# Key halves summed on VectorE before the ones product in latent attention, and empty bf16 products at three places around score attention

## The edit

For the groups q = 1 to 12, VectorE adds the two key halves of E into ES (which lies in the memory of HN), and TensorE multiplies ES by ones with one product where it had two that accumulate. The new `key_sums(q)` stands in VectorE's order behind `context` at odd n. ScalarE's normalisation of the first half of the tokens, which writes HN, waits for group 12's products. Beside this, 8 empty products follow the last product of the latent stage, 6 follow `lora_turned(0)`, and before the router's transposes 32 stand in place of 16, released by the second half's `neg` (its row maxima) where it was `es` (its exponentials, two tiles).

```diff
@@ latent_attention
+                ES = HN[:, :, :].rearrange("p (a b) s -> p a b s", a=2)
+                SUMMED = range(1, 13)
@@ TensorE, values(q)
-                            for part in range(3):
+                            for part in range(2 if q in SUMMED else 3):
                                 o = PS[:, XY, part * S:part * S + S] if part < 2 else PS[:, DEN, 0:S]
                                 for kt in range(2):
                                     for i in range(4):
                                         left = CTN[:, 2 * j + kt, 32 * part:32 * part + 32] if part < 2 else ones1[:, 0:32]
                                         m = pe.matmul(o[32 * i:32 * i + 32, :], left, E[:, (2 * q + i // 2) % 4, i % 2, kt, :],
                                                       start=kt == 0, stop=kt == 1, skip_group_check=True)
+                            if q in SUMMED:
+                                pe.wait_ge(s["es"], 2 * (q - SUMMED[0]) + 2)
+                                for i in range(4):
+                                    m = pe.matmul(PS[32 * i:32 * i + 32, DEN, 0:S], ones1[:, 0:32], ES[:, i // 2, i % 2, :],
+                                                  start=True, stop=True, skip_group_check=True)
                             m.then_inc(s["pv"], 1)
...
                         m.then_inc(s["nx_mr"], 1)
+                        warm(pe, WARM["split"], bank=3)
@@ ScalarE
-                            if 26 <= n < 26 + TT:
-                                if n == 26:
+                            if 0 <= n - 2 * SUMMED[-1] - 2 < TT:
+                                if n == 2 * SUMMED[-1] + 2:
+                                    act.wait_ge(s["pv"], SUMMED[-1] + 1)
                                     act.wait_ge(s["ln_nb"], 2)
                                     act.wait_ge(s["mk"], NT)
-                                t = n - 26
+                                t = n - 2 * SUMMED[-1] - 2
@@ VectorE
+                        def key_sums(q):
+                            v.wait_ge(s["ex"], 2 * q + 2)
+                            if q == SUMMED[0]:
+                                v.wait_ge(s["mk"], NT)
+                            else:
+                                v.wait_ge(s["pv"], q)
+                            for n in range(2 * q, 2 * q + 2):
+                                v.tensor_tensor(ES[:, n % 2], E[:, n % 4, :, 0, :], E[:, n % 4, :, 1, :], ALU.add).then_inc(s["es"], 1)
...
                             if n % 2 and n >= 3:
                                 context((n - 3) // 2)
+                            if n % 2 and n // 2 in SUMMED:
+                                key_sums(n // 2)
@@ mid, TensorE
                         lora_turned(0)
+                        warm(pe, WARM["steps"], bank=MR[1])
                         pe.wait_ge(s[1]["t1_lo"], KC)
                         mid_router(1)
...
                         pe.wait_ge(s[0]["res"], TT)
-                        pe.wait_ge(s[1]["es"], 2)
-                        warm(pe, WARM["mid"], bank=BASE[0])
+                        pe.wait_ge(s[1]["neg"], 1)
+                        warm(pe, 2 * WARM["mid"], bank=BASE[0])
                         transposes(0, s[0]["n3"], s[0]["t3_done"], BASE[0])
```

More of the change, by code:

```diff
@@ L1958, in latent_attention @@
             with Phase() as ph:
-                s = ph.sem(STATS + "nx nx_t nx_hi nx_lo nx_mr ln_nb mk_in mkf mkg mk ln_norm tr_done tr_hi tr_lo sel_z sel kb_hi kb_lo qp q_hi q_lo sc mxd m_hi m_lo mt mt_c "
+                s = ph.sem(STATS + "es nx nx_t nx_hi nx_lo nx_mr ln_nb mk_in mkf mkg mk ln_norm tr_done tr_hi tr_lo sel_z sel kb_hi kb_lo qp q_hi q_lo sc mxd m_hi m_lo mt mt_c "
                            "st ex pv rec ctx c_hi c_lo proj res")
```

## The program it belongs to

```python
# latent attention (_L1_xattn_ref)
scores = jnp.einsum('bhsr,bhlr->bhsl', q_r, k_r)
attn = jax.nn.softmax(scores, axis=-1)
ctx_c = jnp.einsum('bhsl,bld->bhsd', attn, kv_rope)
...
# low-rank feed-forward (_L1_ffn_ref): sigmoid router, top 8 of 64, base + gated low-rank product
out = base + SCALING * lora_out
...
# score attention (_L2_xattn_ref): its output is the softmax itself
scores = jnp.einsum('bsh,bth->bst', qp, kp) * scaling
scores = scores * qc_score
return jax.nn.softmax(scores, axis=-1)
```

## The kernel as it stood

| | |
|---|---|
| median of 3 runs | 1128.38 us (1126.38 to 1134.92) |
| profiled execution, its own time | 1119.47 us |
| its span | 1117.5 us |
| PE busy | 1004.8 us (90%) |
| DVE busy | 715.8 us (64%) |
| ACT busy | 483.4 us (43%) |
| mean granted TensorE clock | 0.951 |

### One profiled run, no edit

The page is one execution under the profiler, slowest core; times in us unless marked ns, Lnnn a source line. Parts: engine busy times, 40 slices in busy tenths (PEclk is TensorE's granted clock), DMA queues, the critical chain, the costliest instruction groups (busy, mean ns, idle before and its releaser), DMA issues. The chain is left out here.

```text
span 1117.5 us, 23219 instructions
## 1 busy us (share of the span) xinstructions
PE 1004.8 (90%) x9278; PEld 821.0 (73%) x9278; DVE 715.8 (64%) x1737; ACT 483.4 (43%) x863; POOL 194.9 (17%) x167
## 2 busy tenths in 40 slices
PE   9979889879998899989899999885798899989998
PEld 5747677757787687878778887674696777778787
DVE  1567778867776675666666666657645677654644
ACT  1447777713334434435243333344342334334443
POOL 4100000020001132444330000033101000133342
PEclk9999999979999999999999999967798999899999
DMA  9500000000001122323000000010100000132232
GB/s 335 198 2 3 2 1 3 2 1 2 2 3 44 55 86 83 105 94 100 8 2 2 2 2 2 1 39 1 38 1 1 3 3 18 35 96 83 93 108 71
DMA packets 17706, 48.27 MB, mean 43 GB/s; under 512 B 3072, under 2 KB 5248, under 8 KB 17472
## 3 DMA queue, kind: packets, MB, share of 16 engines
q1 hardware_dynamic: 17600, 46.80, 12.9%
HBM read 45.61 MB, written 1.05 MB: 42 GB/s over the span
## 5 line engine op out<-in xcount | busy, mean ns | idle before, releaser
L1669 POOL TENSOR_TENSOR p_WML<-p_raw,p_WMH 128x768 fp32r<-128x768 f32 x56 | 103.7, 1852 | 155.5 <-ACT p_WMH L1786 150.0
L1822 ACT ACTIVATE p_AHI<-p_A 128x512 fp32r<-128x512 f32 x62 | 39.1, 631 | 142.0 <-DVE p_A L1909 142.0
L1349 ACT ACTIVATE p_E<-PS 128x768 f32<-128x768 f32 x64 | 51.6, 807 | 86.7 <-PE PS L1206 86.5
L1909 DVE TENSOR_TENSOR p_A<-p_A,PS 128x512 f32<-128x512 f32 x62 | 42.6, 687 | 62.0 <-PE PS L1717 61.1
L1913 DVE TENSOR_TENSOR p_ALO<-p_A,p_AHI 128x512 fp32r<-128x512 f32 x62 | 52.1, 841 | 44.0 <-ACT p_AHI L1822 44.0
L1453 DVE TENSOR_REDUCE p_mx<-PS 128x2 f32<-128x512 f32 x64 | 44.0, 688 | 53.6 <-PE PS L1170 53.4
L745 PE MATMUL PS<-p_FT,p_PTS 128*128 128x128 f32 x512 | 63.8, 278 | 12.0 <-DVE XNS L935 10.7
L745 PEld LDWEIGHTS PS<-p_FT,p_PTS 128*128 128x128 f32 x512 | 60.0, 192 | 17.3 <-DVE p_PTS L976 15.9
L83 PE MATMUL PS<-p_WMH,p_AHI 128*128 128x256 f32 x224 | 62.9, 281 | 1.6 <-DVE p_ALO L1913 1.4
L85 PE MATMUL PS<-p_WMH,p_ALO 128*128 128x256 f32 x224 | 62.6, 279 | 0.0
L84 PE MATMUL PS<-p_WML,p_AHI 128*128 128x256 f32 x224 | 62.6, 279 | 0.0
(11 more groups left out here) (523 smaller groups left out, 3269.9 us busy)
## 6 DMA issues: line engine op xcount, KB each, us to landing
p_raw<-in_moe SPq DMA_DIRECT2D x56, 448.0 KB, 3.3
p_fr<-in_fold SPq DMA_DIRECT2D x16, 480.0 KB, 4.6
p_raw<-in_wpack SPq DMA_DIRECT2D x8, 416.0 KB, 5.8
p_early_raw<-in_moe SPq DMA_DIRECT2D x6, 448.0 KB, 3.3
CP<-in_consts SPq DMA_DIRECT2D x1, 1725.0 KB, 9.1
XS<-in_x SPq DMA_DIRECT2D x1, 1024.0 KB, 14.4
W2R<-in_ffn SPq DMA_DIRECT2D x4, 256.0 KB, 3.4
p_W3R<-in_ffn SPq DMA_DIRECT2D x4, 256.0 KB, 3.3
```

The source lines that it names most:

```text
L1349: act.activation(E[:, n % 4], PS[:, ST:ST + 2, 0:384], ACT.Exp, scale=scale).then_inc(s["ex"], 1)
L1669: g.tensor_tensor(WML[:, n % RING, :], raw[:, i % RAW, 0:SEL], WMH[:, n % RING, 0:SEL].bitcast(F32), ALU.subtract).then_inc(s["w_lo"], 1)
L1909: v.tensor_tensor(A[:, b, :], A[:, b, :], PS[:, GS_BANK, :], ALU.mult).then_inc(s["ag"], 1)
```

## Expected

The prediction took TensorE to bound the latent attention loop, with VectorE beginning to pace it after the change. Its terms, 3 + 4 + 0 with 1 us more, made about 8 us less: 1120.5 us, range 1110 to 1129.

## Timing with the edit

The kernel now needs 0.69% less time.

The changed kernel takes 1118.84 us (median of 7 runs, 1116.63 to 1121.84), the kernel before 1126.76 us beside it (7 runs): 7.9 us less, a ratio of 0.9931 with a 95% interval of 0.9911 to 0.9952. The profiled execution of the changed kernel has a span of 1114.8 us, only 2.7 us under the profiled one of before, though the medians lie 7.9 us apart. The stages show why. The table gives starts and lengths, each the difference of two start times in the timeline. "Latent" runs from the loop's first reciprocal to the first product of `mid`, "low-rank" from there to ScalarE's normalisation for the score attention, "score" to its normalisation for the router, "router" to the first product of the next stage, "rest" to the end.

A forecast was written before the change was run, and what follows sets the result against it.

The forecast's parts named there:

- TensorE bounds the loop, and the half product is worth 0.5 us for 12 groups: Latent attention loop: TensorE hardly waits; halving the 1.05 us product with ones saves 0.5 us a group, 6 us at most.
- VectorE's additions overdraw the slack, so 0.2 to 0.3 us a group stay, 3 us in all: Latent loop: additions of 1.4 us a group overdraw 0.93 us before the maxima transpose; VectorE begins pacing; 3 us stay.
- Six empty products fill the idle stretch behind the first turned low-rank block, eight more part of the idle stretch ahead of the stage, and this holds the clock, at 6 in 10, for 4 us: Stage behind the loop: filled idle stretches hold the clock up, full clock saving 6 us; chance 6 in 10, so 4 us.
- Thirty-two empty products ahead of the router's transposes in place of 16 cost 1.5 us and may win 3 to 4 us at the router's products: zero: Before the router: transposes finish 1.5 us later; router products win 3 to 4 us if clock stays high; counted zero.
- One us more for a clock held earlier: Added to the sum of 3 + 4 + 0: 1 us more gained where the clock is held earlier.
- The other side, 1130 us: Whole kernel: VectorE paces the loop fully (0 us), clock falls regardless, longer empty products and barrier cost 2 us: 1130 us.

## Looking back

### Why the prediction was right in its sum, and where its steps were off

The main cause of the measured gain is the halved product with ones: TensorE paces the loop of the latent attention, the product fell from 1.05 us to 0.61 us a group, the group's gap from 9.97 us to 9.56 us in the mean, and the latent stage from 148.35 us to 143.50 us. With the additions and the halved product alone, and no empty product added, the stage took 143.11 us and the kernel 3.8 us less. The rest of the 7.9 us comes from the clock in the stage behind: 4.1 us if the 3.8 are taken off, 2.3 us by the kernel that had only the empty products (its interval doesn't exclude zero). With the eight empty products ahead of that stage and the six inside it together, its low-rank part took 24.7 to 27.3 us in three traces, against 28.7 to 29.8 us in five traces that had one of the two sets or none. Over all executions, the clock granted in the whole kernel had a median of 0.946 to 0.948 in the three kernels with both sets and of 0.942 in the kernel before. A difference of 0.006 is what some 13 us at half clock make in 1120 us (an estimate from these numbers).

- *TensorE bounds the loop, and the half product is worth 0.5 us for 12 groups.* Right. It is 0.44 us, because a row of 8 instructions (0.61 us) is more than half a row of 16 (1.05 us): 12 times 0.44 is 5.3 us. Alone it brought 5.2 us in the latent stage, in the whole change 4.9 us.
- *VectorE's additions overdraw the slack, so 0.2 to 0.3 us a group stay, 3 us in all.* This is the step that failed: 0.41 us a group stayed, 4.9 us in all. The prediction moved the low half of the queries by the whole length of the additions, 1.4 us. But VectorE had sat idle 0.75 us just before that instruction, until ScalarE had delivered, and the additions took that idle time first: as counted from the context multiply, the low half came 0.36 us later. Of the 0.93 us of slack ahead of TensorE's transpose of the maxima 0.15 us were left, and TensorE was busy 80.0 us of 80. The price of an addition was right: 0.68 us measured, 0.69 us taken. The Trainium skill (VectorE: DVE Perf Modes, "The TRN2 errata") gives 691 ns for an fp32 addition of 512 elements; the additions here, 679 to 687 ns each, agree within 2%.
- *Six empty products fill the idle stretch behind the first turned low-rank block, eight more part of the idle stretch ahead of the stage, and this holds the clock, at 6 in 10, for 4 us.* Size near. The six alone (1.46 us, where 1.3 was put) brought the low-rank part from 29.78 us to 29.54 us, with two stretches at half clock, and the kernel nothing (1127.02 against 1127.27 us). The eight alone brought the part 1.1 us, the drop behind stayed, and the kernel gained nothing (1128.30 us). Only together did they hold the clock at 1.00 for 25 us (5.0 us less), in two traces of three; in the third it fell for 10.2 us behind the very same pauses, and 2.5 us were gained. The prediction put both fillings under one chance and left open that each is worth little without the other; even with both, what follows varies from run to run. The Trainium skill (TensorE: Matmul & The Clock Gate, Part 1) says that the activity windows behind the clock run free of the kernel; the two traces with equal pauses and unequal clocks agree with that.
- *Thirty-two empty products ahead of the router's transposes in place of 16 cost 1.5 us and may win 3 to 4 us at the router's products: zero.* Right as a sum. The transposes began 1.97 us after ScalarE started on their input instead of 0.95 us, so the cost was 1.0 us; the router part took 24.8 us in both traces with 32 products, and 23.6 to 25.4 us in six with 16. With 16 left as they were and all else changed the kernel took 1118.49 us, with 32 it took 1118.84 us. The 3 to 4 us weren't won: the 2.33 us pause before the transposes of the second half of the tokens stayed, and the clock fell behind it to half as before.
- *One us more for a clock held earlier.* The eight products gave this, 1.1 us in the low-rank part, when alone; but they cost 0.4 us at the end of the latent stage in all four traces that had them (148.75 us twice against 148.35 and 148.34 us without the sums; 143.50 and 143.48 us against 143.11 us with them).
- *The other side, 1130 us.* VectorE didn't pace the loop, and the clock held in the low-rank part. Of the 2 us put for empty products and barrier, 0.4 us are seen at the barrier: from the last reciprocal to the next stage it took 11.51 us, where the kernel with the sums alone took 11.10 us (and the kernel before 11.50 us); another 1.0 us is the later start of the transposes.

So the 8 us forecast for 7.9 us measured were made up of 3 from the loop and 4 + 1 from the clock, where 4.9 and about 3 were found: a loop term too small by 1.9 us met a clock term too large by about as much. That the sum fits to 0.1 us is luck.

What stays open: the parts, taken by medians, add up to 6.1 us (3.8 and 2.3), the whole is 7.9 us; each has an interval of about 2.4 us either way, so that this difference isn't evidence of anything. How often the clock holds with both fillings can't be said from three traces.

### What to carry to other kernels

When work moves to a second engine, don't add its length to that engine's next deadline: look first for idle time in front of the deadline, for it is used up before anything shifts. Put the wait for the moved work behind the products that don't need it: here it cost nothing behind the 1.9 us of value products, while a kernel that made the additions without using them, with the wait ahead of the value products, waited 0.77 us a group (one execution, its gap 10.83 us against 10.00 us). Judge empty products by the stages of several traces and not by one span: two fillings that bring 1.1 us and 0.2 us in a stage when alone can bring 5 us together, and the same pauses can still end in either clock.

### What the runs showed that was not expected

The same TensorE timeline (pauses of 1.55 us and about 0.46 us, then the six empty products) was followed by a granted clock of 1.00 in the trace of the whole change, and of 0.66 over 15 us in that of the kernel that differs by having 16 empty products, not 32, some 25 us further on. In stages that no edit touched, the length differed by as much as the effect under study: 322.4 to 327.4 us behind the router, with the granted clock there between 0.96 and 0.93 in the mean, while the latent loop's 11 gaps, all at full clock, came out at 109.61 or 109.62 us in four traces without the sums and at 105.20 or 105.21 us in three with them.
